# First attention: VectorE's program written out by tile, three PSUM banks of scores, and one PSUM bank shared by value sums and turnings

### What is the reference?

```python
def _L0_xattn_ref(qkv, y):
    N_HEADS = 16
    bs, width, length = qkv.shape           # 64, 64, 256
    ch = width // N_HEADS                   # 4
    q = qkv.reshape(bs * N_HEADS, ch, length)
    k = v = y.reshape(bs * N_HEADS, ch, -1)
    scale = 1.0 / math.sqrt(math.sqrt(ch))
    weight = jnp.einsum('bct,bcs->bts', q * scale, k * scale)
    weight = jax.nn.softmax(weight.astype(jnp.float32), axis=-1).astype(weight.dtype)
    a = jnp.einsum('bts,bcs->bct', weight, v)
    return a.reshape(bs, -1, length)
...
    x = x + _L0_xattn_ref(_layernorm(x, axis=-1), ctx_2048)
    x = x + _L0_ffn_ref(_layernorm(x, axis=-1), L0_ffn_A, L0_ffn_Bw, L0_ffn_Wg)
    x = x + _L1_xattn_ref(_layernorm(x, axis=-1), ctx_2048, ctx_2048, ...)
    ...
```

### Which lines change?

- VectorE's loop over rounds of four tiles is written out for all 32 tiles. The maxima have two buffers. The splitting of a tile's maxima comes after the first head step of the next tile; statistics come after head step 3, their aggregation, written straight to its place without a copy, after 4, and the inversion after 5. Waits between these are fewer.
- The scores for the exponentials have three banks in turn instead of two.
- The value sums have half a bank, emptied by ScalarE after each group of four heads (`PACK`), so twice a tile. The other half of that bank holds the turned values or the turned maxima.
- A tile's values are turned in head step 1 of the tile before and its maxima in head step 5 (before: 4 and 2). Both lie between two groups of value sums: TensorE waits for ScalarE's take of the last group, and the first value sums of the next group, both halves in one, wait for ScalarE's take of what was turned.
- In SyncE's program the loads of queries and keys come ahead of the transfers of the rows of maxima.

The diff, with unchanged lines cut:

```diff
@@ -376,18 +376,19 @@
...
         raw = [st.sb(f"raw{u}", [P, 2, W]) for u in range(2)]
-        mx = st.sb("mx", [P, 2, G, I])
+        mx = [st.sb(f"mx{u}", [P, 2, G, I]) for u in range(2)]
         mhl = [st.sb(f"mhl{u}", [P, 2, G, 2, I], BF16) for u in range(2)]
...
         ps_a = [st.ps(f"ps_a{k}", [P, 2, 2, W]) for k in range(2)]
-        ps_e = [st.ps(f"ps_e{k}", [P, 2, W]) for k in range(2)]
-        ps_o = st.ps("ps_o", [P, 2, W])
+        EB = 3
+        ps_e = [st.ps(f"ps_e{k}", [P, 2, W]) for k in range(EB)]
         ps_m = st.ps("ps_m", [P, 512])
-        ps_v = ps_m[:, 0:2 * P]
-        ps_mt = ps_m[0:G * 2 * I, 2 * P:3 * P].bitcast(BF16)
+        ps_o = ps_m[:, 0:W]
+        ps_v = ps_m[:, W:2 * W]
+        ps_mt = ps_m[0:G * 2 * I, W:W + P].bitcast(BF16)
@@ -434,7 +435,7 @@
-                    at(sp, o_free, t + 2)
+                    at(sp, o_free, 2 * t + 3)
                     at(sp, nd_loaded[u], ND * h + 1)
@@ -462,11 +463,11 @@
...
                     out(t, h, u)
-                    if not last or s + 2 < QUAD:
-                        max_rows(t + 2, (s + 2) % QUAD, u)
                     if not last:
...
                         load_qk(r + 1, s)
+                    if not last or s + 2 < QUAD:
+                        max_rows(t + 2, (s + 2) % QUAD, u)
@@ -533,6 +534,7 @@
...
                     at(pe, mt_out, m_taken + 1)
+                    at(pe, o_free, 2 * t - 1 if t else 1)
                     for c in range(2):
@@ -541,7 +543,8 @@
...
                     at(pe, mt_out, t + 1)
-                    at(pe, v_ready, v_taken + 1, alone=True)
+                    at(pe, v_ready, v_taken + 1)
+                    at(pe, o_free, 2 * t if t else 1)
                     for c in range(2):
@@ -561,24 +564,26 @@
...
                         at(pe, m_loaded[s], NM * r + NM + 1)
-                    at(pe, e_done, G * (I * t + i) + g + 1)
+                    n = G * (I * t + i) + g
+                    at(pe, e_done, n + 1)
                     for c in range(2):
-                        ins = nc.tensor.matmul(ps_e[g % 2][:, c, :], k_sb[s][:, g, i, c * P:(c + 1) * P], q_sb[s][:, i, :],
+                        ins = nc.tensor.matmul(ps_e[n % EB][:, c, :], k_sb[s][:, g, i, c * P:(c + 1) * P], q_sb[s][:, i, :],
                                                start=True, stop=True)
-                    if i == 0 and c == 0:
-                        at(pe, v_ready, t + 2)
-                        at(pe, o_free, t + 1)
+                    j = i % PACK
+                    if j == 0 and c == 0:
+                        at(pe, v_ready, min(t + 1, NT - 1) + 2)
+                        at(pe, mt_out, min(t + 1, NT - 1) + 2 if i else t + 2)
+                        at(pe, o_free, 2 * t + i // PACK + 1)
                     if c == 0:
-                        at(pe, e_done, G * (I * t + i) + G + 2)
-                    j = i % PACK
+                        at(pe, e_done, G * (I * t + i) + G + EB)
                     band = slice(LEAD - CELL * j, LEAD - CELL * j + PACK * CELL)
                     for g in range(G):
-                        ins = nc.tensor.matmul(ps_o[ROWS * g:ROWS * g + PACK * CELL, i // PACK, :], v5[u][:, c, I * g + i, band],
+                        ins = nc.tensor.matmul(ps_o[ROWS * g:ROWS * g + PACK * CELL, :], v5[u][:, c, I * g + i, band],
                                                pr[(i % 2) * G + g][:, c, :], start=(j == 0 and c == 0), stop=(j == PACK - 1 and c == 1),
@@ -589,12 +594,12 @@
...
                             pass_a(t, 0, t, i, gp)
-                    if t == 0:
-                        turn_m(0, 0, 1)
...
-                def values_of_head_before(t, i, c):
+                        if t == 1 and i == 1:
+                            turn_m(0, 0, 1)
...
+                def values_before(t, i, halves):
                     n = I * t + i - 1
-                    if n >= 0:
+                    for c in halves if n >= 0 else ():
                         values(n // I, n // I % 2, n % I, c)
@@ -605,19 +610,20 @@
...
                                 pass_a(t + AHEAD, (t + AHEAD) // QUAD, (t + AHEAD) % QUAD, i, g // 2)
-                            if g % 2 == 1:
-                                values_of_head_before(t, i, g // 2)
-                        if i == 2 and t + 1 < NT:
-                            turn_m(t + 1, 1 - u, t + 1)
-                        if i == 4 and t + 1 < NT:
-                            turn_v(t + 1, (t + 1) // 2, 1 - u, t + 2)
-                for c in range(2):
-                    values_of_head_before(NT, 0, c)
+                            if g == 1 and i == 1 and t + 1 < NT:
+                                turn_v(t + 1, (t + 1) // 2, 1 - u, t + 1)
+                            if g == 1 and i == 5 and t + 1 < NT:
+                                turn_m(t + 1, 1 - u, t + 2)
+                            if g % 2 == 1 and i % PACK != 1:
+                                values_before(t, i, (g // 2,))
+                            if g == G - 1 and i % PACK == 1:
+                                values_before(t, i, (0, 1))
+                values_before(NT, 0, (0, 1))
...
                 prepare(act, env)
-                act.sem_inc(e_done, 2)
+                act.sem_inc(e_done, EB)
                 act.sem_inc(o_free, 1)
@@ -639,13 +645,15 @@
...
                         at(act, av_done, I * t + i + 1)
-                    at(act, e_ready, G * (I * t + i) + g + 1)
-                    nc.scalar.activation(pr[(i % 2) * G + g][:], ps_e[g % 2][:], ACT.Exp).then_inc(e_done, 1)
...
-                def take_o(t):
-                    at(act, o_stored[t % 2], NO * (t // 2) + 1)
-                    at(act, av_done, I * t + I + 2)
-                    nc.scalar.activation(raw[t % 2][:], ps_o[:], ACT.Copy).then_inc(o_free, 1)
+                    n = G * (I * t + i) + g
+                    at(act, e_ready, n + 1)
+                    nc.scalar.activation(pr[(i % 2) * G + g][:], ps_e[n % EB][:], ACT.Exp).then_inc(e_done, 1)
...
+                def take_o(t, k):
+                    if k == 0:
+                        at(act, o_stored[t % 2], NO * (t // 2) + 1)
+                    at(act, av_done, I * t + PACK * (k + 1) + 2)
+                    nc.scalar.activation(raw[t % 2][:, k, :], ps_o, ACT.Copy).then_inc(o_free, 1)
@@ -653,66 +661,66 @@
...
                             exps(t, i, g)
-                            if t and i == 1 and g == 0:
-                                take_o(t - 1)
-                        if i == 3 and t + 1 < NT:
-                            take_m(t + 1, (t + 1) // QUAD, (t + 1) % QUAD, (t + 1) % 2)
-                        if i == 5 and t + 1 < NT:
-                            take_v(t + 1, (t + 1) % 2)
-                take_o(NT - 1)
+                            if i == 1 and g == 0 and t + 1 < NT:
+                                take_v(t + 1, (t + 1) % 2)
+                            if i == 5 and g == 0 and t + 1 < NT:
+                                take_m(t + 1, (t + 1) // QUAD, (t + 1) % QUAD, (t + 1) % 2)
+                        if i == 0 and t:
+                            take_o(t - 1, 1)
+                        if i == 4:
+                            take_o(t, 0)
+                take_o(NT - 1, 1)
-                nc.vector.memset(ps_o[:], 0.0).then_inc(bank_zero, 1)
+                nc.vector.memset(ps_m[:], 0.0).then_inc(bank_zero, 1)
                 vec.sem_inc(a_free, 2)
-                def maxima(t, u, between=()):
-                    for i in range(I):
-                        for gp in range(2):
-                            at(vec, a_ready, 16 * t + 2 * i + gp + 1)
-                            nc.vector.tensor_reduce(mx[:, :, 2 * gp:2 * gp + 2, i].rearrange("p c g -> p g c"), ps_a[gp][:], AX.X, ALU.max).then_inc(a_free, 1)
-                        if 0 <= i - I + len(between):
-                            c.join()
-                            between[i - I + len(between)]()
+                def reduce(t, i):
+                    for gp in range(2):
+                        at(vec, a_ready, 16 * t + 2 * i + gp + 1)
+                        nc.vector.tensor_reduce(mx[t % 2][:, :, 2 * gp:2 * gp + 2, i].rearrange("p c g -> p g c"), ps_a[gp][:],
+                                                AX.X, ALU.max).then_inc(a_free, 1)
...
+                def split_maxima(t):
+                    m, part = mx[t % 2], mhl[t % 2]
                     at(vec, m_turned, t + 1)
                     at(vec, a_free, 16 * t + 18)
-                    c.link(nc.vector.tensor_scalar(mhl[u][:, :, :, 0, :], mx[:], -1.0, None, ALU.mult))
-                    c.step(nc.vector.scalar_tensor_tensor(mhl[u][:, :, :, 1, :], mx[:], -1.0, mhl[u][:, :, :, 0, :], ALU.mult, ALU.subtract))
+                    c.link(nc.vector.tensor_scalar(part[:, :, :, 0, :], m[:], -1.0, None, ALU.mult))
```

(53 more changed lines are left out.)

### What does the profiler show before the change?

How to read it: one execution, slowest core, us unless ns; L and a number is a source line. 1 busy time by engine, 2 the same in 40 slices (tenths; PEclk the granted TensorE clock), 3 DMA queues, 4 the chain that set the end, 5 groups by cost and what they waited for, 6 DMA issues and landing times. The chain is left out here.

```text
span 3656.7 us, 73800 instructions
## 1 busy us (share of the span) xinstructions
PE 2967.7 (81%) x23362; PEld 2172.3 (59%) x23363; DVE 2109.2 (58%) x4949; ACT 1486.2 (41%) x3303; POOL 673.4 (18%) x674
## 2 busy tenths in 40 slices
PE   1899999998788467289967657958639999999999
PEld 0333333333677233266645446748539999999999
DVE  7888888884563488731156531163655555555554
ACT  0667777777222233133323314513333333333332
POOL 3112122200001366330131060165310000000000
PEclk9999999999899799579988578979879999999999
DMA  6123333321601100121122023431130000000000
GB/s 184 33 92 98 96 95 97 91 59 34 184 0 46 27 21 17 58 95 45 61 68 89 1 84 123 129 90 56 36 104 1 6 6 6 6 0 6 6 6 6
DMA packets 220430, 206.69 MB, mean 57 GB/s; under 512 B 44227, under 2 KB 200544, under 8 KB 220278
## 3 DMA queue, kind: packets, MB, share of 16 engines
q1 hardware_dynamic: 211062, 179.57, 16.5%
q0 software_dynamic: 9216, 25.12, 2.0%
HBM read 130.17 MB, written 79.04 MB: 57 GB/s over the span
## 5 line engine op out<-in xcount | busy, mean ns | idle before, releaser
L676 DVE TENSOR_REDUCE l0a_mx<-l0a_ps_a 128x4 f32<-128x1024 f32 x512 | 609.8, 1218 | 103.0 <-PE l0a_ps_a L556 90.7
L643 ACT ACTIVATE l0a_pr<-l0a_ps_e 128x512 f32<-128x512 f32 x1024 | 559.4, 595 | 211.0 <-PE l0a_ps_e L566 203.3
L3326 DVE SCALAR_TENSOR_TENSOR l3f_sg<-l3f_sg,l3f_wt,l3f_ps_u 128x96 f32<-128x96 f32 x1024 | 253.2, 309 | 304.5 <-ACT l3f_sg L918 304.5
L918 ACT ACTIVATE l3f_sg<-l3f_ps_g 128x384 f32<-128x384 f32 x256 | 125.9, 492 | 569.2 <-PE l3f_ps_u L831 568.8
L581 PE MATMUL l0a_ps_o<-l0a_pr,l0a_v 128*20 128x256 f32 x4096 | 329.6, 394 | 5.6 <-issue 5.5
L566 PE MATMUL l0a_ps_e<-l0a_q,l0a_k 128*128 128x256 bf16 x2048 | 321.7, 279 | 2.1 <-ACT l0a_pr L643 1.1
L831 PE MATMUL l3f_ps_g<-l3e_gate,l3f_xt 128*128 128x384 f32 x1536 | 316.7, 341 | 0.0
L831 PE MATMUL l3f_ps_u<-l3e_up,l3f_xt 128*128 128x384 f32 x1536 | 309.6, 336 | 0.0
L831 PE MATMUL l3f_ps_y<-l3e_down,l3f_ht 128*128 128x256 f32 x1536 | 306.0, 295 | 1.6 <-DVEq L983 1.6
L566 PEld LDWEIGHTS l0a_ps_e<-l0a_q,l0a_k 128*128 128x128 bf16 x2048 | 147.2, 98 | 234.2 <-ACT l0a_pr L643 182.2
L831 PEld LDWEIGHTS l3f_ps_u<-l3e_up,l3f_xt 128*128 128x128 f32 x1536 | 271.5, 188 | 0.0
(11 more groups left out here) (535 smaller groups left out, 5338.4 us busy)
## 6 DMA issues: line engine op xcount, KB each, us to landing
l0a_q<-l0a_qs SPq DMA_DIRECT2D x128, 96.0 KB
l0a_k<-l0a_ks SPq DMA_DIRECT2D x128, 96.0 KB
slots_in<-zero SPq DMA_DIRECT2D x1, 10240.0 KB, 32.8
l2e_xi<-slots_in SPq DMA_DIRECT2D x80, 128.0 KB, 2.1
slots_out<-l2e_yo SPq DMA_DIRECT2D x80, 128.0 KB, 1.7
l3w_raw<-l_grouped SPq DMA_DIRECT2D x16, 384.0 KB, 3.9
wbuf<-in_L_ffn_W_dram SPq DMA_DIRECT2D x4, 1408.0 KB, 12.5
l0a_o_rows<-l0a_raw SPq DMA_DIRECT2D x128, 40.0 KB
```

What stands on the lines that cost most here:

```text
L643: nc.scalar.activation(pr[(i % 2) * G + g][:], ps_e[g % 2][:], ACT.Exp).then_inc(e_done, 1)
L676: nc.vector.tensor_reduce(mx[:, :, 2 * gp:2 * gp + 2, i].rearrange("p c g -> p g c"), ps_a[gp][:], AX.X, ALU.max).then_inc(a_free, 1)
L918: nc.scalar.activation(sg[g % 2][:], ps_g[g % 2][:, 0:W], ACT.Silu).then_inc(sems.sg_ready, 1)
L3326: c.step(nc.vector.scalar_tensor_tensor(h[:, cols], sg[:, cols], w.wt[u][:, k:k + 1], ps[:, cols], ALU.mult, ALU.mult))
```

### How fast was the old version?

| | before |
|---|---|
| time, median of 3 runs | 3655.35 us (3654.48 to 3659.56) |
| the profiled execution's own time | 3658.42 us |
| its span in the profile | 3656.7 us |
| PE busy over the span | 2967.7 us (81%) |
| DVE busy | 2109.2 us (58%) |
| ACT busy | 1486.2 us (41%) |
| POOL busy | 673.4 us (18%) |
| reductions for the maxima, L676 | 609.8 us in 512, 1218 ns each |
| exponentials, L643 | 559.4 us in 1024, 595 ns each |

### Did it help?

New time over old: 0.9818, so faster.

The changed kernel takes 3589.79 us (median of 4 runs, 3589.05 to 3591.96) against 3656.06 us: 66.3 us less, a ratio of 0.9818 (95% interval 0.9801 to 0.9835). The profile after has a span of 3590.2 us.

The account below looks back on a forecast made before the run. TensorE was taken to set the pace in even stretches, with VectorE's clustered work adding loss. Gains of 25 and 8 us less some 3 us of cost gave 30 us less: 3625 us, range 3604 to 3647.

Parts of the forecast that it names:

- a cost of 3 us: Waits of the turnings for the shared bank and ScalarE's second take of value sums: some 3 us lost.
- The third bank of scores brings little by itself: ScalarE has idle time in every step.: Score banks between TensorE and ScalarE in the first attention: little gain claimed, with no separate size.
- Sixteen half steps and two turnings: TensorE's work per tile, about 23.5 us; a half step is two score passes, a maxima pass and half a value sum.
- another 0.3 us: Dropped copy and spreading of VectorE's work: perhaps 0.3 us a tile on 28 tiles, 8 us.
- expected to overrun by about half a microsecond: VectorE's inversion, once a tile: the only work still overrunning the two banks of maxima, by about half a microsecond.
- VectorE's small work: Inversion, statistics, copy and splitting within three head steps: spreading takes 23 tiles from 25.3 to 24.2 us, giving 25 us.
- clear of GpSimd's burst: VectorE's splitting, moved one head after the tile's end: GpSimd's burst should be over by then; no separate size.
- The way to the other side: Two TensorE waits per tile before turnings, and late maxima transfers: 2 us a tile, about 3680 us; slower 0.07.

### Why was the prediction wrong?

The prediction was 3625 us, 30 us less; the kernel takes 3589.8 us, 66.3 us less, below the range of 3604 to 3647. The direction was right; one mechanism was seen and somewhat oversized, the other was dismissed.

**The main cause of the result is in two parts, which add up.** The larger: TensorE, which sets the pace, no longer waits for ScalarE. Banks, orders and turnings as changed, with VectorE's program of before, save 38.8 us (3617.5 us); nothing was put down for this but a cost of 3 us. The third bank of scores carries it: with two banks instead, and all else as in the changed kernel, it takes 3645.3 us, 55.5 us more. The smaller: VectorE's new program alone saves 26.7 us (3629.6 us). Together 65.5 of 66.3 us. SyncE's new order of loads was not run alone. In plain tiles of both orders the waits found are those named below, none of them for a transfer.

**The step that failed: "The third bank of scores brings little by itself: ScalarE has idle time in every step."** ScalarE does idle, 0.28 to 0.40 us in each half step of 1.43 us. But idle time can only be used if there is a bank to fill meanwhile. With two banks TensorE is at most one pair of passes ahead, and each of ScalarE's takes (an instruction that empties sums or turned values, 0.37 to 0.59 us) can reach TensorE as a wait. With two banks in the changed kernel TensorE stands 0.74 us and 0.58 us a tile between two score passes, behind such takes. Moving a take then only moves the wait: in the old order TensorE lost 0.81 us a tile at the first value sum; with that sum put later it lost 0.21 + 0.59 us at the score passes, and the time did not fall (3633.2 us against 3629.6 us). With three banks those waits are gone, and the exponentials work off the lag behind the takes. What a third bank does in the old order was not measured.

**A second misreading: what a tile must take.** Sixteen half steps and two turnings were put at 23.5 us, and a plain tile at 24.2 us was expected to give up another 0.3 us. It went from 24.28 to 23.03 us. Sixteen half steps of 1.425 us are 22.8 us. With VectorE's new program but the old order, a tile has 1.5 us on top: 0.81 us for the bank of sums, 0.27 and 0.24 us for the two turnings, and 0.18 us at the inversion, which was expected to overrun by about half a microsecond. In the changed kernel the turnings add 0.13 and 0.10 us, since the two half steps around each take 2.98 and 2.95 us instead of 2.85, and nothing else is left. The 3 us allowed for waits of the turnings were a gain of some 0.3 us a tile instead.

**The part that was right in kind: VectorE's small work.** It was said that inversion, statistics, copy and splitting together, stretched beside GpSimd, make TensorE stand, and that spreading removes this; 33 us were put down for it. With that part alone the tiles beside GpSimd, 24.3 to 28.4 us before, take 24.3 us each, and the kernel saves 26.7 us. Two details of it were wrong. The splitting was expected to be clear of GpSimd's burst, but one of its steps still takes 2.12 us beside it; what changed is that VectorE has caught up by then, so TensorE waits 0.68 us instead of 1.88 us. And the dropped copy brought nothing: with the small work clustered but written out the kernel takes 3600.9 us without the copy and 3597.9 us with it. The copy took 1.10 us because a GpSimd operation held it; without the copy the same operation holds the next instruction, a step of the splitting, for 1.15 us. The place of the work is worth 11.1 us in the changed kernel. VectorE's old program costs 16.6 us more there, or 19.5 us counted from the clustered kernel with the copy. With place and copy ruled out, this is left to its loop, its joins (waits for its own last instruction) and its single buffer of maxima. Behind the splitting VectorE idles 0.35 us a tile, 0.77 us at the loop's jump, where the written-out program doesn't idle. In one round TensorE stands 1.65, 1.31, 1.06 and 0.19 us for a bank of maxima instead of 1.21, 0.44 and 0.40 us, and the clock is 0.98 from 500 to 700 us instead of 1.00. The shares of these weren't separated.

A splitting step of 64 elements takes 0.18 us alone and 2.12 us beside a GpSimd operation of 2.14 us, while the reductions take 1.22 us either way. The Trainium skill's page "SBUF — State Buffer", section "SBUF: two separate sides", says that the port pair that VectorE and GpSimd share is an exclusive lock, held for a whole instruction, and its section "Who interferes with whom" that a reduction never contends on trn2. The trace agrees: the step ends 0.04 us after the GpSimd operation.

**The clock was not priced.** Before, the granted clock was 0.97 from 500 to 700 us: it stood at 0.59 from 540 to 545 us, the lower level of 1.2 GHz for most of it, right after TensorE had stood still for 1.88 us. It fell so once in most rounds of four tiles. After the change, with VectorE's program alone, and with the clustered work written out it is 1.00. A matmul group behind the standstill took 0.60 us instead of 0.39 us. Removing a standstill gave back more than its own length: with VectorE's new program alone the tile fell from 28.2 to 24.3 us, 3.9 us for a standstill of 1.88 us. This is within the 26.7 us, not beside them.

**The way to the other side did not come about.** It said that two points a tile where TensorE waits for ScalarE before it turns could cost more than is gained. No such wait stands in the rows: each turning follows the pass before it at once. What costs time there is too few banks of scores behind the turnings: with two, TensorE stands 1.32 us a tile between score passes, and the kernel takes 3645.3 us, 0.3% below the kernel before and 15.7 us above the old order with VectorE's new program.

### What carries over to other kernels?

Where one engine sets the pace and feeds another through PSUM banks, count the banks against the longest interruption of the consumer, not against its mean load: here an engine that was idle a quarter of the time still held up its feeder at its side jobs. Moving the side job was no cure while the banks were two; it moved the wait. Small work on a helper engine costs least where that engine has caught up. An instruction that looks long because another engine holds it is no saving when dropped, if the next one is held in its place. A written-out sequence can be worth more than the instruction it saves.

### What did the runs show of the hardware that was not expected?

- A wait that the profile calls "issue" was one for a semaphore: the 0.74 us before the tile's first value sum ended with ScalarE's take of the bank, 0.59 us long from 715.51 us. In other rows a weight load is shown to wait 0.42 us at every half step, mostly for ScalarE, and the pace of 1.43 us doesn't change with a third bank. The same 0.42 us stand there under ScalarE's name at some half steps and as "issue" at others, so the name alone doesn't show a wait for ScalarE.
- A splitting step of 64 elements a partition on VectorE was held for 2.12 us beside GpSimd, and a copy of 2 elements for 1.10 us. Each ended within 0.05 us of the GpSimd operation beside it. With the copy dropped the next instruction was held for 1.15 us instead, and the kernel gained nothing.
- A turning on TensorE costs 0.27 us between a value sum and a score pass, but 0.13 us between a maxima pass and a score pass with the value sum's halves joined behind it.
